# Adjacency of a graph network read in two wide transfers with its zeros, in place of six narrow ones

## What was changed

The host lays the adjacency of a trio out as two halves of 128 rows by 3 blocks by 300 values with the zeros in place (3600 bytes a row), where it was 160 rows of 300 values (1200 bytes) per half. A half is loaded in one transfer that writes all 128 partitions: two transfers per trio in place of six, and 921,600 bytes per trio in place of 384,000. The clearing of `adj` at the start and the wait for it are gone. In the first stage the loads of the first three trios come as six transfers, one with every third tile from tile 10, where they came as 18, one with each of tiles 10 to 27. Everything that is multiplied stays the same.

```diff
--- before.py
+++ after.py
@@ -44,9 +44,7 @@
 assert BODY % TAIL_SLOTS == 0 and GROUPS % 2 == 0 and LAST % 2 == 0 and ROW_SLOTS % 2 == 0
 
 
-SPANS = (((0, 64), (48, 112), (96, 128)), ((0, 32), (16, 80), (64, 128)))
 SOURCES = (((0, 50), (50, 100), (100, 125)), ((0, 25), (25, 75), (75, 125)))
-SPAN_ROWS = sum(high - low for low, high in SPANS[0])
 
 
 def is_first(r):
@@ -213,29 +211,23 @@
                     sp.wait_ge(emb_transposed, entry_of(t - TABLE_SLOTS) + 1)
                 sp.dma_start(emb_rows[:, s, :, :], emb_v[t]).then_inc(emb_loaded[s], 16)
 
-            def load_block(r, s, half, b):
+            def load_half(r, s, half):
                 slot = (s // TRIO) % ADJ_SLOTS
-                low, high = SPANS[half][b]
-                at = sum(last - first for first, last in SPANS[half][:b])
-                sp.dma_start(adj[low:high, slot, half, b, :],
-                             adjacency[r * (BODY // TRIO) + s // TRIO, half, at:at + high - low])\
-                    .then_inc(adj_loaded[slot], 16)
+                sp.dma_start(adj[:, slot, half, :, :].rearrange("p b c -> p (b c)"),
+                             adjacency[r * (BODY // TRIO) + s // TRIO, half]).then_inc(adj_loaded[slot], 16)
 
             def load_adj(r, s):
                 for half in range(2):
-                    for b in range(3):
-                        load_block(r, s, half, b)
+                    load_half(r, s, half)
 
             load_emb(0)
             sp.dma_start(ident[:, :], identity).then_inc(ident_loaded, 16)
             sp.dma_start(bias_agg[:, :], b_agg).then_inc(agg_bias_loaded, 16)
             for t in range(1, TABLE_TILES):
                 load_emb(t)
-                if t == ADJ_FROM:
-                    sp.wait_ge(zeroed, 2)
-                k = t - ADJ_FROM
-                if 0 <= k < 6 * ADJ_SLOTS:
-                    load_block(0, k // 6 * TRIO, k % 6 // 3, k % 3)
+                k, left = divmod(t - ADJ_FROM, 3)
+                if left == 0 and 0 <= k < 2 * ADJ_SLOTS:
+                    load_half(0, k // 2 * TRIO, k % 2)
 
 
             def step(r, s):
@@ -260,7 +252,6 @@
             pool.dma_start(bias_ih[:, :], b_ih.partition_broadcast(128)).then_inc(biases_loaded, 16)
             pool.dma_start(bias_tab[:, :], b_tab.partition_broadcast(128)).then_inc(biases_loaded, 16)
             pool.iota(lane[:, :], [[0, 1]], base=0, channel_multiplier=1).then_inc(lane_ready, 1)
-            pool.memset(adj[:, :, :, :, :], 0.0).then_inc(zeroed, 1)
             pool.memset(result[:, :, :, :], 0.0).then_inc(zeroed, 1)
             pool.dma_start(item[:, :], items).then_inc(items_loaded, 16)
 
@@ -373,7 +364,7 @@
                 slot, adj_slot, c = s % ROW_SLOTS, (s // TRIO) % ADJ_SLOTS, s % TRIO
                 pe.wait_ge(rows_loaded[slot], 32 * (r * (BODY // ROW_SLOTS) + s // ROW_SLOTS + 1))
                 if c == 0:
-                    pe.wait_ge(adj_loaded[adj_slot], 96 * (r * (BODY // (TRIO * ADJ_SLOTS)) + s // (TRIO * ADJ_SLOTS) + 1))
+                    pe.wait_ge(adj_loaded[adj_slot], 32 * (r * (BODY // (TRIO * ADJ_SLOTS)) + s // (TRIO * ADJ_SLOTS) + 1))
                 if not (is_first(r) and s < AGG_BANKS):
                     pe.wait_ge(split_done, g - AGG_BANKS + 1)
                 for n in range(2):
@@ -617,7 +608,7 @@
                 nc.vector.tensor_tensor(result[0:HALF, at:at + 2, :, :], diff[0:HALF, at:at + 2, :, :],
                                         new[0:HALF, at:at + 2, :, :], ALU.add).then_inc(result_ready, 1)
 
-            dve.wait_ge(zeroed, 2)
+            dve.wait_ge(zeroed, 1)
             for s in range(2):
                 x_low_part(0, s)
 
@@ -649,12 +640,11 @@
     a[:GRAPHS] = np.asarray(r_A).reshape(GRAPHS, NODES, 2, NODES)
     blocks = a.reshape(TRIOS, TRIO, GROUP_GRAPHS, NODES, 2, NODES).transpose(0, 2, 5, 1, 4, 3).reshape(
         TRIOS, 2, HALF, BLOCK)
-    adjacency = np.zeros((TRIOS, 2, SPAN_ROWS, BLOCK), np.float32)
+    adjacency = np.zeros((TRIOS, 2, 128, 3, BLOCK), np.float32)
     for half in range(2):
-        at = 0
-        for (low, high), (first, last) in zip(SPANS[half], SOURCES[half]):
-            adjacency[:, half, at + first - low:at + last - low] = blocks[:, half, first:last]
-            at += high - low
+        for b, (first, last) in enumerate(SOURCES[half]):
+            adjacency[:, half, first:last, b] = blocks[:, half, first:last]
+    adjacency = adjacency.reshape(TRIOS, 2, 128, 3 * BLOCK)
     tokens = np.zeros((COLUMNS // 2 * GROUP,), np.int32)
     tokens[:GRAPHS * NODES] = np.asarray(r_items).reshape(-1)
     items = np.zeros((COLUMNS, 128), np.int32)
```

## What the kernel has to compute

```python
hidden = emb[items]                                   # 2048 x 50 x 128
input_in  = A[:, :, :50] @ (hidden @ w_in.T  + b_in)  + b_iah
input_out = A[:, :, 50:] @ (hidden @ w_out.T + b_out) + b_oah
gi = concat([input_in, input_out]) @ w_ih.T + b_ih    # 3 x 128 per node
gh = hidden @ w_hh.T + b_hh
i_r, i_i, i_n = split(gi, 3); h_r, h_i, h_n = split(gh, 3)
reset, update = sigmoid(i_r + h_r), sigmoid(i_i + h_i)
new = tanh(i_n + reset * h_n)
return new + update * (hidden - new)
```

## The kernel as it stood

| what | before |
|---|---|
| time, median of 3 runs | 1421.3 us |
| profiled execution: own time / span | 1420.6 us / 1418.8 us |
| TensorE busy (multiplications) | 1395.6 us, 98% |
| VectorE, ScalarE, GpSimd busy | 1123.2, 1009.4, 864.9 us |
| moved by DMA, whole span | 473.48 MB, mean 334 GB/s |
| first multiplication of a row from the stored table | at 137.9 us |
| one group on the chain of waits, 1370 to 1400 us | 1.02 us `aggregate` + 2.10 us `gates` = 3.12 us |
| TensorE's waits for a transfer in `aggregate` (L383) | 4.3 us, one time |

### Its profile

How to read it: one execution, slowest core, us unless ns; L and a number is a source line. 1 busy time by engine, 2 the same in 40 slices (tenths; PEclk the granted TensorE clock), 3 DMA queues, 4 the chain that set the end, 5 groups by cost and what they waited for, 6 DMA issues and landing times.

```text
span 1418.8 us, 29607 instructions
## 1 busy us (share of the span) xinstructions
PE 1395.6 (98%) x8952; PEld 1391.2 (98%) x8952; DVE 1123.2 (79%) x2016; ACT 1009.4 (71%) x2157; POOL 864.9 (61%) x865
## 2 busy tenths in 40 slices
PE   7998999999999999999999999999999999999998
PEld 6998999999999999999999999999999999999998
DVE  7986778778778778778777777877877877877877
ACT  2334777777777777777777777777777777777776
POOL 4002776676666666666666666666666666666660
PEclk9999999999999999999999999999999999999999
DMA  8998999999999999999999999999999999999993
GB/s 303 413 395 342 341 369 350 342 339 329 339 338 335 335 324 335 341 331 333 342 333 337 335 340 325 335 339 336 331 339 334 335 329 330 336 342 331 337 338 111
DMA packets 166806, 473.48 MB, mean 334 GB/s; under 512 B 31360, under 2 KB 81856, under 8 KB 166768
## 3 DMA queue, kind: packets, MB, share of 16 engines
q0 software_dynamic: 65440, 320.84, 66.0%
q1 hardware_dynamic: 93856, 112.91, 24.5%
q10 hardware_dynamic: 7472, 39.26, 6.8%
HBM read 380.60 MB, written 92.27 MB: 333 GB/s over the span
## 4 chain that ended last, share of the span: by engine, by line
PE 96%; DMA 2%; DVE 1%; issue 0%; ACT 0%; SPq 0%; POOL 0%; POOLq 0%; DVEq 0%
PE gate_ps L400 60%; PE agg_ps L383 29%; PE gate_ps L342 6%; DMA emb_rows<-emb 1%; PE agg_ps L328 1%; DMA table<-rows 0%; DMA bias_agg<-b_agg 0%; DMA rows<-table,near_index 0%; DVE rows L547 0%; PE gate_ps L313 0%; DVE diff L611 0%; DVE result L617 0%; DVE clamped L576 0%; DVE spread L517 0%; DVE new L592 0%
## 5 line engine op out<-in xcount | busy, mean ns | idle before, releaser
L299 POOL DMA_INDIRECT rows<-table,near_index x812 | 842.2, 1037 | 484.4 <-issue 216.0
L400 PE MATMUL gate_ps<-w_high,x_high 128*125 128x384 f32 x1640 | 594.8, 363 | 1.1 <-ACT gate_ps L470 1.1
L400 PE MATMUL gate_ps<-w_high,x_low 128*125 128x384 f32 x1640 | 556.0, 339 | 0.0
L400 PE MATMUL gate_ps<-w_low,x_high 128*125 128x384 f32 x1640 | 552.4, 337 | 0.0
L383 PE MATMUL agg_ps<-adj,rows 125*128 125x150 f32 x3280 | 486.1, 291 | 4.3 <-DMA rows<-table,near_index 4.3
L383 PEld LDWEIGHTS agg_ps<-adj,rows 125*128 125x128 f32 x3280 | 463.9, 189 | 4.6 <-DMA rows<-table,near_index 4.6
L462 ACT ACTIVATE x_high<-agg_ps 128x500 fp32r<-128x500 f32 x410 | 244.1, 595 | 168.6 <-PE agg_ps L383 166.0
L480 ACT ACTIVATE rz<-gate_ps 125x512 f32<-125x512 f32 x410 | 244.7, 597 | 147.5 <-PE gate_ps L400 146.3
L592 DVE TENSOR_TENSOR new<-rz,rows 125x256 f32<-125x256 f32 x410 | 174.7, 426 | 195.3 <-ACT rz L480 185.0
L584 DVE TENSOR_TENSOR x_low<-agg_ps,x_high 128x500 fp32r<-128x500 f32 x410 | 279.1, 681 | 50.2 <-ACT x_high L462 8.8
L400 PEld LDWEIGHTS gate_ps<-w_high,x_high 128*125 128x125 f32 x1640 | 306.1, 187 | 1.4 <-DVE x_low L584 1.4
(11 more groups left out here) (42 smaller groups left out, 444.2 us busy)
## 6 DMA issues: line engine op xcount, KB each, us to landing
out<-result SPq DMA_DIRECT2D x205, 256.0 KB
adj<-adjacency SPq DMA_DIRECT2D x548, 75.0 KB
table<-rows ACTq DMA_DIRECT2D x49, 768.0 KB, 6.7
rows<-table,near_index POOLq DMA_INDIRECT x812, 6.2
adj<-adjacency SPq DMA_DIRECT2D x274, 37.5 KB
emb_rows<-emb SPq DMA_DIRECT2D x49, 128.0 KB, 6.4
item<-items POOLq DMA_DIRECT2D x1, 432.0 KB, 4.2
w_all<-w_ih ACTq DMA_DIRECT2D x1, 384.0 KB, 4.4
```

The lines of the kernel that those rows point to most:

```text
L299: pool.indirect_dma_start(out=rows[:, slot, q, :], out_offset=None, in_=table, in_offset=bass.IndirectOffsetOnAxis(ap=near_index[:, part, ...
L400: last = nc.tensor.matmul(pair[0:HALF, q * BANK:q * BANK + GATES * HIDDEN], x[:, x_slot, 2 * n + q, 0:HALF], w[:, n, :], start=False, stop ...
```

## Forecast, written ahead of the run

The prediction took TensorE to bound the second stage, with the open question whether DMA could give 392 GB/s. It summed 1421 + 19 = 1440 us, 8 times in 10 between 1418 and 1530 us.

## Measured

The kernel needs nearly the same time, 0.18% more.

The kernel became a little slower: 1424.24 us (1422.52 to 1425.25, 19 runs) against 1421.1 us (1419.83 to 1423.09, 19 runs). The ratio is 1.0018, with a 95% interval of 1.0012 to 1.0024. The profiled execution of after took 1425.06 us, with a span of 1423.2 us; 4.4 us lie between the two spans.

The account below looks back on a forecast made before the run.

Parts of the forecast that it names:

- TensorE bounds the second stage: Second stage: TensorE is busy all of every stretch from 180 us on, 3.12 us a group, never waiting for transfers.
- the saved issues and the clearing lie off the path: Four of six SyncE issues per trio and GpSimd's clearing go; neither is on the path.
- the second stage would fall slightly short of bandwidth: Second stage: full speed needs 392 GB/s; the middle taken, slightly short of bandwidth, adds 19 us.
- its own working gives 23 us: Second stage: at 385 GB/s a trio takes 9.53 us, so 136 trios take 23 us more.
- wider rows cost less per byte: DMA traffic: wider rows should cost less per byte than 1200-byte ones; no size given.
- the table stage, near its DMA limit, would lose 0 to 4 us: First stage, near its DMA limit at 413 GB/s: 1.6 MB more for the first three trios, 0 to 4 us.
- the likeliest case, 1440 us: Whole kernel: second stage slightly short of bandwidth, 1421 + 19 = 1440 us; slower by over 0.2% had chance 0.61.

## Afterwards

### Why the prediction was wrong

The main cause of the measured outcome: the kernel lost 3 us (1421.1 to 1424.24 us) because the first stage, which works out and stores the table and in which DMA already moved some 413 GB/s, has to carry 1.61 MB more for the first three trios. With the old narrow loads put back for these three trios alone, and wide loads for all others, the kernel took 1421.51 us, as before the change (ratio 0.9997). With only the bytes of these first loads raised in the old kernel it took 1425.64 us. With 1.84 MB more on top of the change it took 1427.95 us.

- That TensorE bounds the second stage, and that the saved issues and the clearing lie off the path: right. TensorE is busy for 400 of 400 us in the middle of it, before and after. SyncE's time waiting for results to store rose from 618.6 to 1014.3 us; it had time to spare, and nothing came of it. With the wide second stage, and the old loads and the clearing at the start, the kernel was as fast as before (1421.51 us), fewer issues or not.
- That the second stage would fall slightly short of bandwidth, 19 us in the sum: wrong, and this is the step that failed. The forecast asked whether DMA could give the 392 GB/s that the wide form needs, and took about 385 GB/s, because 364 GB/s was the most that this mix had been seen to sustain. (At 385 GB/s its own working gives 23 us; why 19 went into the sum it does not say.) But 364 GB/s was only what the kernel had moved, not what DMA could give: gathers landed in 6.7 us, hardly later than the 6.4 us at 333 GB/s. The wide form sustained 419 GB/s from 180 to 240 us, and 392 GB/s, all that was needed, from 400 to 800 us, with TensorE busy throughout. The term measured 0: the wide second stage with the old start took 1421.51 us, which is 1.7 us faster to 0.9 us slower than the kernel before. The forecast had the evidence in hand (landing times that hardly grew, a share that read 1.03 at both 364 and 413 GB/s) and took a middle between it and the highest rate seen.
- That wider rows cost less per byte: right as far as the whole queue shows; the forecast gave it no size. SyncE's queue (adjacency, stores of results, embedding tiles) took 24.5% of 16 x 1418.8 us for 112.91 MB before, 20.3 GB/s for one engine; after, 33.9% of 16 x 1423.2 us for 186.52 MB, 24.2 GB/s.
- That the table stage, near its DMA limit, would lose 0 to 4 us: right. 1.61 MB at 413 GB/s is 3.9 us. The first multiplication of a stored row came 3.3 us later in the profiled executions (141.22 against 137.91 us). With only these bytes raised in the old kernel the time rose by 4.2 us, in the change itself by 3.1 us. This term is the whole result; the forecast priced it beside the larger one, and its sum, 1421 + 19, has no entry for it.
- The range, 1418 to 1530 us, held the time, but the likeliest case, 1440 us, was 16 us too high. The direction came out right by the smaller term; by the larger one, which made slower the likeliest outcome, it was luck.

The two profiled executions lie 4.4 us apart; beyond the 3.3 us, 1.1 us are lost right after the table stage. There TensorE's granted clock is at 0.50 (1.2 GHz of 2.4) for a while around its wait for the first gather, and its first group of stored rows took 6.10 us in place of 4.97, where 3.12 us is the rule later. In the two traces without more bytes in the table stage (the kernel before, and the wide second stage with the old start) the clock fell only after that wait, stayed low for 3.4 us, and this group took 4.97 and 4.90 us. In all six traces with more bytes it fell during the wait, stayed low for 6.8 us, and the group took 5.29 to 6.10 us. So this loss goes with the added bytes in the traces, each of one execution; how much of it the other executions have, and what sets the length of the low stretch, stays open.

The Trainium skill, page "DMA: Bandwidth & Descriptors", section Specifications, gives about 358 GB/s as the limit of the chip's memory for one core and 435 GB/s as the ceiling of the fabric. By the first figure, 3.67 MB per trio would take 10.25 us in place of 9.36, an estimate from that page, and the second stage would have become slower. The trace disagrees: 419 GB/s for 60 us and 392 GB/s for 400 us, with one core at work. It agrees with the same page's section Bandwidth, which has 425 GB/s for one load of 16 MB with the neighbouring core idle, and with the ceiling of 435 GB/s, which none of these stretches passes.

### What to carry to other kernels

A DMA share near 1 does not say that the DMA engines are full: look at whether landing times grow with the rate, and above all at whether the bounding engine ever waits for a transfer. In the wide form the gathers landed in 9.3 us instead of 6.7 between 150 and 240 us, and TensorE still waited for none from 180 to 240 us. When a transfer is made larger for simplicity, price it stage by stage; a stage with slack takes 0.54 MB more every 9.36 us for nothing (72 MB in all), and one that is at its DMA rate pays for 1.61 MB more or less in full: 3.1 us in the change and 4.2 us in the old kernel, where they take 3.9 us at 413 GB/s. Here the wide form could be had for nothing by leaving the first three trios narrow, with the clearing, which measured the same time as before (1421.51 us).

### What the runs showed of the hardware that was not expected

- The time that a packet takes depends on what else is in flight. GpSimd's queue has the same 65,440 packets and 320.84 MB in all eight traces here, but its packets took 57.8% of 16 x 1423.2 us after, 201 ns each, and 66.0% of 16 x 1418.8 us before, 229 ns each. Every run with narrow loads in the second stage shows 65.1% to 66.0%, every one with wide loads 57.6% to 57.9%. So beside the narrow loads (1200-byte rows in six small transfers) the gathers' packets were slower, and the share stayed near 1 at 335 and at 392 GB/s. Whether the length of the rows does it or the number of transfers, no run tells apart.
- A loop may have its code fetched again in each pass, by what stands around it. Two kernels with wide loads at the start and narrow ones in the loop read 63 packets of code on one queue, the kernel before and the five others 16 to 18. In these two SyncE stood still for 3.2 to 5.4 us behind the branch that closes its loop, in each of nine passes, against at most 0.30 us in the six others; transfers came late, and TensorE waited 7.7 us and 5.3 us for adjacency. Both kernels took 1429.8 us, 4 to 6 us more than the bytes at the start explain. The Trainium skill, page "Runtime: NRT & Kernel Launch", section "Instruction fetch mechanics", says that a taken branch to code outside the small window that an engine holds has to fetch it before going on; the trace agrees as far as packets and pauses go, and no run here moved the code alone.
